# One gate chain for both sequences, an earlier second norm, and filling matmuls in the first three slots

### What does this kernel compute?

```python
x = x + _layernorm(attn(_layernorm(x)))      # gated delta rule
x = x + _layernorm(ffn(_layernorm(x)))       # 8 small experts, the best 2 per token

# in attn, x is the normalised input
beta = sigmoid(x @ w_b) * 2.0
g = -exp(A_log) * softplus(x @ w_a + dt_bias)
q, k, v = [causal_conv_silu(x @ w, conv) for ...]      # 4 taps
q, k = l2norm(q), l2norm(k)
# per head and token: S = S * exp(g); delta = (v - k.S) * beta; S += k delta^T; o = q.S
y = rms(o) * norm_w * silu(x @ w_g)
return y @ w_out
```

### Which lines change?

1. The gate of both sequences goes in one chain: sequence b's decays and betas are put on their own partitions (the weights lie behind 32 columns of zeros, and a shifted view of them moves the second sequence's outputs by 32), the matmuls of both add into one bank, and every step works on both. There is one store of 32 rows instead of two of 16.
2. `norm(1)` and both `n_ab` are issued in `FIRST_ORDER`, except for the fp16 parts of the second x, which go to slot 0. The first weight split comes ahead of the first x's passes on ACT.
3. `WARM` is filled: 89 fp16 products of constants (256 columns each), 25 in `FIRST_ORDER`, 40 in slot 0, 24 in slot 1. Those ahead of slot 1 multiply ones by ones in bank `bu`, those of slot 1 the identity by a mask in bank `cs`.
4. The orders of the first part and of slots 0, 1 and 2 are new. The steady and the closing orders are as they were.
5. `b_sel` of item 0 no longer waits for DVE's constants.

The core of the diff (of the tables only the first lines):

```diff
 SLOT_1_ORDER = """
-    s_q0 a_silu1.1 b_kT.1 k_out.1 b_E1.1 b_kk0.1 s_o.1 a_proj2.1 b_sq0.1 b_n0.1 b_ss.1 b_rc.1 b_w1.1 b_ev00.1 b_ev01.1
...
+    a_silu1.1 b_kT.1 k_out.1 b_sq0.1 k_mix.1 warm15.1 b_kk0.1 s_q0 b_n0.1 b_ss.1 s_ql0 warm16.1 warm17.1 b_E1.1 b_rc.1
...
 FIRST_ORDER = """
-    n_bn0 n_mv0 n_ve0 n_rs0 n_sh0 n_xn0 n_xq0 n_turn0 n_zero n_xT0 n_xU0 s_q0 n_scale n_xh0 s_ql0 s_q1 n_xl0 s_ql1 s_q2
...
+    n_zero n_bn0 n_mv0 s_q0 n_ve0 n_rs0 warm0 n_sh0 s_ql0 warm1 n_xn0 warm2 n_bn1 warm3 n_xq0 n_turn0 n_mv1 n_ve1 warm4
...
-WARM = {}
+WARM = {'warm0': 5, 'warm1': 5, 'warm2': 5, 'warm3': 5, 'warm4': 5, 'warm5': 4, 'warm6': 4, 'warm7': 4, 'warm8': 4, 'warm9': 4, 'warm10': 4, 'warm11': 4, 'warm12': 4, 'warm13': 4, 'warm14': 4, 'warm15': 3, 'warm16': 3, 'warm17': 3, 'warm18': 3, 'warm19': 3, 'warm20': 3, 'warm21': 3, 'warm22': 3}
...
+        def gate_inputs(b):
             if (yield f"n_ab{b}"):
                 s.need(pe, 0, f"n_xT{b}", f"n_xU{b}")
                 pe.wait_ge(s_ab, 16)
+                shifted = slice(QUAD * (1 - b), QUAD * (1 - b) + P)
                 for k in range(KT):
-                    ins = pe.matmul(ab[b][:], wab[:, k, :], xT[b][:, k, :], start=k == 0, stop=k == KT - 1)
+                    ins = pe.matmul(ps_b[:], wab[:, k, shifted], xT[b][:, k, :], start=b == 0 and k == 0,
+                                    stop=b == 1 and k == KT - 1)
...
-            if (yield f"g_abs{b}"):
-                s.need(act, 0, f"n_ab{b}")
-                s.need(act, b - 1, f"g_add{b - 1}")
...
+            if (yield "g_abs"):
+                s.need(act, 0, "n_ab1")
+                act.wait_ge(s_small, 16 * N_SMALL)
...
+            if (yield "g_th"):
+                s.need(act, 0, "g_max")
...
+        def store_decays():
+            s.need(sp, 0, "g_rows")
+            sp.dma_start(g_dram[:, :], rows[0:NB * H, :]).then_inc(s_row, 16)
...
-                    if i == 0:
-                        pool.wait_ge(s_set, N_SET)
...
+        def warm(lag_of, bank, weights, columns, *after):
+            for name in [name for name in lag_of if name in WARM]:
                 if (yield name):
-                    s.need(pe, NIT - 1, f"c_u{CH - 1}")
+                    s.need(pe, *after)
                     for _ in range(WARM[name]):
...
+                        pe.matmul(bank[:, 2 * DV:4 * DV], weights, columns, start=True, stop=True)
...
+        issue_slot(FIRST_LAG, [(norm(0), 0), (gate_inputs(0), 0), (warm(FIRST_LAG, bu, ones, ones_wide, -1), 0), (norm(1), 0), (gate_inputs(1), 0), (zeros_and_copies(), 0), (split(0), 0)])
...
-        store_decays(0)
+        store_decays()
```

More of the change, by code:

```diff
@@ L437, in build @@
         })
-        both = lambda *steps: [f"{step}{b}" for b in range(NB) for step in steps]
-        s.series("n_dve", both("n_bn", "n_mv", "n_ve", "n_sh", "n_xU", "n_xl"))
-        s.series("n_act", both("n_xn", "n_xT", "n_xh"))
-        s.series("n_pool", both("n_rs", "n_xq"))
-        s.series("n_pe", both("n_turn", "n_ab"))
-        s.series("g_act", both("g_abs", "g_exp", "g_th", "g_ln", "g_rows"))
-        s.series("g_dve", both("g_max", "g_add", "g_spt", "g_beta", "g_cums"))
-        s.series("g_pe", both("g_turn", "g_cum", "g_rmm"))
+        for b in range(NB):
+            s.series(f"n_dve{b}", [f"{step}{b}" for step in ("n_bn", "n_mv", "n_ve", "n_sh", "n_xU", "n_xl")])
+            s.series(f"n_act{b}", [f"{step}{b}" for step in ("n_xn", "n_xT", "n_xh")])
+            s.series(f"n_pool{b}", [f"{step}{b}" for step in ("n_rs", "n_xq")])
+        s.series("g_act", ["g_abs", "g_exp", "g_th", "g_ln", "g_rows"])
+        s.series("g_dve", ["g_max", "g_add", "g_spt", "g_beta", "g_cums"])
+        s.series("g_pe", ["g_turn", "g_cum", "g_rmm"])
         for name, n in (("s_q", 4), ("s_ql", 4), ("s_g", 2), ("s_gl", 2)):
@@ L712, in decay @@
[L712 to L723 removed]
+                each = alog[:].unsqueeze(1).unsqueeze(1).broadcast_to([P, CH, NB, H])
@@ new lines, in decay @@
+                s.done(dve.tensor_tensor(by_chunk, turned[:, :, 0], each, ALU.mult), "g_spt")
+            if (yield "g_beta"):
+                s.need(dve, 0, "g_turn")
+                for b in range(NB):
+                    ins = dve.tensor_scalar(tok(1)[:, b], of_items(turned[:, :, 1, b]), 1.0, None, ALU.add)
+                s.done(ins, "g_beta")
+            if (yield "g_cum"):
+                s.need(pe, 0, "g_spt", "g_beta")
+                s.done(pe.matmul(gt[:, 0:CH * NB * H], upper, rate[:], start=True, stop=True), "g_cum")
@@ new lines, in decay @@
+            if (yield "g_rmm"):
+                s.need(pe, 0, "g_spt")
+                for m in range(CH):
+                    ins = pe.matmul(gr[0:NB * H, m * P:(m + 1) * P], by_chunk[:, m].rearrange("p b r -> p (b r)"), upper,
+                                    start=True, stop=True)
+                s.done(ins, "g_rmm")
+            if (yield "g_cums"):
+                s.need(dve, 0, "g_cum")
+                sums = gt[:, 0:CH * NB * H].rearrange("p (x b r) -> p x b r", b=NB, r=H)
+                for b in range(NB):
+                    ins = dve.tensor_copy(tok(0)[:, b], of_items(sums[:, :, b]))
+                s.done(ins, "g_cums")
@@ L726, in build @@
+            if (yield "g_rows"):
+                s.need(act, 0, "g_rmm")
+                s.done(act.mul(rows[0:NB * H, :], gr[0:NB * H, :], -1.0), "g_rows")
+        def store_decays():
+            s.need(sp, 0, "g_rows")
+            sp.dma_start(g_dram[:, :], rows[0:NB * H, :]).then_inc(s_row, 16)
         s_wp, s_wd, s_wq, s_wa = [sem(n) for n in ("e_pe", "e_dve", "e_pool", "e_act")]
@@ L915, in decays @@
                         s.need(act, i, "b_sel")
-                        s.need(act, 0, f"g_cums{i % NB}")
+                        s.need(act, 0, "g_cums")
                         for u in range(4 * g, 4 * g + 4):
```

213 lines of the change are left out of this document (86 added, 127 removed).

### What did one profiled run look like?

How to read it: one execution, slowest core, us unless ns; L and a number is a source line. 1 busy time by engine, 2 the same in 40 slices (tenths; PEclk the granted TensorE clock), 3 DMA queues, 4 the chain that set the end, 5 groups by cost and what they waited for, 6 DMA issues and landing times.

```text
span 601.1 us, 18667 instructions; the slowest of 8 cores (596.7 to 601.1 us)
## 1 busy us (share of the span) xinstructions
PE 556.3 (93%) x5996; PEld 455.5 (76%) x5996; DVE 540.9 (90%) x1365; ACT 484.1 (81%) x1470; POOL 342.5 (57%) x500
## 2 busy tenths in 40 slices
PE   2766799999999999999999999999999999998996
PEld 1353568887878888888888888888888788887775
DVE  3756899999999999999999999999999899979898
ACT  3875789998989989898998899889998888865440
POOL 3204555756566656756575667656766474654851
PEclk9878899999999999999999999999999999999999
DMA  7041023102220303020302030203020300000001
GB/s 210 19 126 30 11 74 72 34 20 68 36 52 12 75 7 81 2 85 2 86 2 85 2 86 2 86 2 86 3 49 3 67 3 15 3 2 1 2 2 70
DMA packets 26287, 25.11 MB, mean 42 GB/s; under 512 B 2601, under 2 KB 21426, under 8 KB 26194
## 3 DMA queue, kind: packets, MB, share of 16 engines
q1 hardware_dynamic: 25154, 23.82, 15.6%
q10 hardware_dynamic: 1040, 0.10, 0.1%
HBM read 22.80 MB, written 1.11 MB: 40 GB/s over the span
## 4 chain that ended last, share of the span: by engine, by line
PE 71%; DVE 8%; issue 5%; ACT 5%; POOL 5%; DMA 4%; SPq 1%; POOLq 0%; DVEq 0%; ACTq 0%
PE ps_a L801 12%; PE ps_a L1233 6%; PE ps_b L943 6%; PE ps_a L975 5%; PE cs L1131 5%; PE co L1159 4%; PE b L1056 4%; PE bu L1093 3%; PE co L1158 3%; PE b L1041 3%; PE cs L1115 3%; PE cs L1146 3%; DMA wout<-in_w_out 3%; PE co L1206 2%; PE ps_b L959 2%
## 5 line engine op out<-in xcount | busy, mean ns | idle before, releaser
L816 DVE SCALAR_TENSOR_TENSOR cv<-ps_a,taps,cv 128x511 f32<-128x511 f32 (+2 forms) x192 | 142.0, 743 | 11.1 <-ACT cv L809 9.8
L1061 ACT CAST tt<-b 128x256 f16<-128x256 f32 x192 | 75.8, 395 | 21.0 <-PE b L1056 20.7
L1225 POOL TENSOR_TENSOR yT_lo<-yT,yT_hi 128x256 f16<-128x256 f32 x64 | 43.2, 676 | 81.5 <-ACT yT_hi L1218 81.5
L1049 DVE TENSOR_TENSOR m<-b,const 128x256 f16<-128x256 f32 x192 | 79.8, 415 | 10.4 <-PE b L1041 9.0
L1098 ACT CAST tt<-bu 128x256 f16<-128x256 f32 x192 | 76.2, 397 | 1.0 <-PE bu L1093 0.7
L809 ACT ACTIVATE cv<-ps_a,taps 128x512 f32<-128x512 f32 x64 | 44.2, 692 | 29.7 <-PE ps_a L801 29.7
L1041 PE MATMUL b<-tt,bhi 128*128 128x64 f16 x768 | 53.8, 193 | 7.4 <-ACT tt L1061 4.2
L987 DVE SCALAR_TENSOR_TENSOR bat<-ps_a,w,dec 128x256 f32<-128x256 f32 x128 | 53.1, 477 | 4.8 <-DVE w L865 2.9
L1003 POOL TENSOR_TENSOR tt<-bat,const 128x512 f16<-128x512 f32 x32 | 37.1, 1160 | 33.8 <-PE b L1079 33.8
L1056 PE MATMUL b<-m,tt 128*128 128x64 f16 x768 | 54.2, 193 | 0.9 <-DVE m L1049 0.8
L1093 PE MATMUL bu<-tt,m 128*128 128x64 f16 x768 | 53.9, 193 | 0.1
(11 more groups left out here) (295 smaller groups left out, 1832.9 us busy)
## 6 DMA issues: line engine op xcount, KB each, us to landing
grow<-g_scratch SPq DMA_DIRECT2D x32, 256.0 KB, 6.8
wqkv<-in_w_qkv SPq DMA_DIRECT2D x8, 512.0 KB, 7.4
gam<-g_scratch SPq DMA_DIRECT2D x32, 96.0 KB, 3.4
wgate<-in_w_gate SPq DMA_DIRECT2D x8, 256.0 KB, 5.2
wout<-in_w_out SPq DMA_DIRECT2D x8, 256.0 KB, 5.4
x_in<-in_x SPq DMA_DIRECT2D x4, 256.0 KB, 6.5
out_y<-e_hth SPq DMA_DIRECT2D x2, 256.0 KB, 2.0
const<-in_const SPq DMA_DIRECT2D x1, 448.0 KB, 9.7
```

The source lines that it names most:

```text
L816: s.done(dve.scalar_tensor_tensor(y[:, r:], ps[:, 0:T - r], tap[:, j, TAPS - 1 - r:TAPS - r], y[:, r:], ALU.mult, ALU.add), f"a_tap{j}{r}")
L1049: s.done(dve.tensor_tensor(half_of(m1[:, l, units(g), :], l, 0), half_bank(bank, l), half_of(mask[:, l, :].unsqueeze(1).broadcast_to([P, 4 ...
L1061: s.done(act.copy(even, half_bank(bank, l)), f"b_Ve{l}{g}")
```

### How long did it take before?

| | us |
|---|---|
| median of 3 runs | 602.89 (601.47 to 602.95) |
| profiled execution | 602.48 |
| its span, slowest core (core 0) | 601.1 |
| spans of the 8 cores | 596.7 to 601.1 |
| PE busy | 556.3 (93%) |
| DVE busy | 540.9 (90%) |
| ACT busy | 484.1 (81%) |
| POOL busy | 342.5 (57%) |

### What was predicted before the run?

The start was taken as latency-bound, a chain of single steps with matmuls at half clock. Gate 3.7, twelve projections 1.6, further clock 1.2 and orders 0 sum to 6.5 us: 602.5 to 596.0, range 590.5 to 601.

### Did it help?

Change in run time: -1.1%.

The changed kernel takes 595.49 us (median of four executions, 594.07 to 597.52), the kernel before, timed beside it, 602.47. The ratio is 0.9888, 95% interval 0.9861 to 0.9916: 1.1% faster, 7.0 us. The forecast of 596.0 us is met within about half a microsecond. Where the time came from is another matter, and most of what follows is about that.

The account below looks back on a forecast made before the run.

Parts of the forecast that it names:

- 3.7 for the gate: Start: joined, earlier gate brings the first scaling of the key products from 47.00 to 43.3, gaining 3.7 us.
- 0 for the orders: Slots 1 and 2: new orders taken as 0, with up to 8 us to gain in slot 1, 1 in slot 2.
- Filler and clock: 2.8: Start: filling matmuls keep the clock up, 1.6 us at the twelve projections plus 1.2 us further on.
- The 1.2 for key products and next projection: Slot 1: full clock there would give 2.4 us; half taken, 1.2, with bounds 0 and 2.4.
- The 1.6 for the twelve projections: Behind the first scaling: twelve projections at full clock, 2 x 1.30 us instead of 4.19, 1.6 less.
- The gate itself: Joined gate chain: 8.8 us instead of 10.7, starting at 22.8 instead of 28.74, rows ready at 31.6.
- The rule weighed in the prediction: Rival, gate's table loads: the removed load is worth 2.66 us, not 1.28; 594.6 us, chance 0.02.
- The filler on the path: Rival, TensorE: filler ahead of the key transpose and in slot 1 delays queued work; 611.5 us, chance 0.07.
- The low clock: Rival, start: clock stays low, gate ends 2.3 us later, nothing regained behind the first scaling; 600 us, chance 0.16.
- No change: Rival, item 0: old second sequence never on its path, its decays now come 4.5 us later; 602 us, chance 0.07.
- the 45 that the prediction itself named: Slot 1: a first scaling of the key products behind 45 us would show the forecast wrong; about 43 was expected.
- The rest follows unchanged: From slot 2 to the end: full pipeline, the 6.5 us shift passes through unchanged.

Follow-up runs that it names:

- e11: Kernel before with the 89 filling matmuls and new orders of slots 1 and 2, two gate chains and late second normalisation kept: 595.72 us, 0.9889.
- e9: Changed kernel with the old order of slot 1, its filler kept at like places, slot 2 in the new order: 599.87 us, 0.9961.
- e8: Changed kernel with the old order of slot 2 alone: 596.79 us, 0.9900.
- e2: Changed kernel with second input weights and first output weights loaded ahead of the decays' store: 595.30 us, 0.9868.
- e3: Changed kernel with 24 more filler products in the wait before slot 1's twelve projections: 595.66 us, 0.9879.
- e13: Changed kernel with earlier weight loads, 24 more filler products, second x loaded ahead of first input weights, weight splits behind both normalisations: 592.20 us, 0.9829.
- e1: Changed kernel without its 89 filling matmuls and nothing else changed: 600.02 us, 0.9958.
- e5: Kernel before with the second x normalised ahead of slot 0, two gate chains, no filling, old orders of slots 1 and 2: 605.30 us, 1.0053.

### Why the prediction came out as it did

The time is right (596.0 against 595.49), and so is the size of the shift at slot 2: 6.5 us forecast, and 74.8 to 68.5 on the latest core. The way to it is not: on the slowest core the gate is worth nothing instead of 3.7, orders and filler together are worth what the whole was to be (e11), and the errors cancel. That the time was met so closely is luck.

**The step that failed: the price of each part by itself, 3.7 for the gate and 0 for the orders.** The 3.7 us is the time from the first scaling at 47.00 to one forecast at 43.3, put down to the joined gate. By the prediction's own rows 2.8 of it need something else: it let the square follow the first exponentials directly, while before, from their end at 42.18 to the square at 45.00, a weight split, four more exponentials and the split of the output weights ran on ScalarE. To drop these is what slot 1's new order does, and with the old order they are there again, gate or no gate (e9). The scaling at 43.3 came on the mean of the cores (43.1), but it takes both parts: on top of the filler 0.3 for the gate without the order (e9), 0.4 for the orders without the gate (e11), 3.8 for both. The orders, mis-sized at 0 with "up to 8 to gain in slot 1" among the bounds, are worth 2.1 us alone, 2.5 on top of the filler, and slot 1's table 4.4 under the early gate. Slot 2's, put at 0 to 1, cannot be told from nothing (e8).

**Why none of the gate on the slowest core: the landing of the second x, and the clock behind it.** The prediction took one transfer of one core (9.4 us, there at 12.9) for all eight. On the cores of the changed kernel the statistics end at 12.8 to 15.4, in e2 and e3, which load in the same order up to there, as late as 16.8. The forecast gate at 22.8 lies in the middle of what came, 20.4 to 24.4, and so does the mask, forecast at 38.8 and on the mean at 38.7. But the time is that of the slowest core, and a chain that waits for two transfers ends with the later of them on the unluckiest core: there the mask starts at 41.55, and before the latest was at 41.73. On core 2 the late half cost twice, 1.7 us of it through matmuls at half clock. The 1.7 us that the gate still brings to the latest first scaling go to the projections at half clock. That an earlier landing carries through to the time is what e13 and its rows speak for; how the loss divides between the landing, the clock and the read-back is not shown.

**Filler and clock: 2.8.** Right in kind, low in size: 4.2 to 4.6 in all three pairs. The 1.2 for key products and next projection came in full, and more: they run at 1.00 on core 2 from 55 on. The 1.6 for the twelve projections came on cores 0, 1 and 5, where six take 1.47 in the chain, and not on core 2, where twelve take 4.45 after an idle wait of 3.16 us. The second 8 of its clock row is this stretch (0.50 from 47.8 to 51.2); the first is the gate's matmuls at half clock (17.1 to 20.5). The wait, which the prediction saw as a place for filler to hide in, was longer than the filler. Filling it (e3) brought the clock and no time; in the one execution traced the late landing stood ahead of it.

**The gate itself** went as worked out. From its first step at 24.40 to the ready rows at 32.73 it took 8.3 us, forecast 8.8; store and read-back 8.5 instead of 7.0; mask and exponentials 2.7 (2.6), square to scaling 2.0 (2.1). The one load left is seen here on core 2:

```profile
26.00 0.59 ACT L674 ACTIVATE e_hth<-ps_b 48x512 f32<-48x512 f32 x1
26.61 1.28 ACT L677 ACT_TABLE_LOAD   x1
27.91 0.63 ACT L677 ACTIVATE e_xf<-e_xf 48x512 f32<-48x512 f32 x1
```

The logarithm starts 1.30 after the load does. The rule weighed in the prediction, 2.66 us for a switch (the Trainium skill, "ScalarE: Activation LUTs", "What ACT_TABLE_LOAD costs"), would have it start at 29.27, so here the measurement decides against it, and that rival with it.

**The other rivals.** The filler on the path (611.5) did not come: slot 1's first key transposes stand at 37.1 to 41.1 us with it and at 39.0 to 41.8 without (e1). The low clock (600) is right for the projections of the slow cores and wrong for the rest. "No change", because item 0 now waits for both sequences, was given 0.07 at 602; its mechanism is what e5 shows (item 0's gate behind the second x, 3 us slower), and it is part of why the gate brings nothing on the slowest core. The scaling at 46.0 on core 2 is beyond the 45 that the prediction itself named as a sign against it.

**The rest follows unchanged:** nearly. From slot 3's key transposes on, the changed kernel's core 2 takes 498.5 us and core 0 498.3, core 0 of before 501.7. The last reads as chance: before, core 0 waited in its steady slots for the output weights (ScalarE's waits from 100 to 560 us: total, times, longest), and two of these slots took 31.9 and 32.1 us instead of 30.7; e13 has the same on its core 4. No run tests it. Core 0's row before:

```profile
ACT wout_hi L649 <- DMA wout<-in_w_out: 2.9, 3, 1.5
```

The prediction's core was the slowest of its execution for that reason, and its sum was made on it. On the latest core at that point (101.8, now 95.5) the start alone gives 6.3 of the 7.0 us.

### What carries over to other kernels?

On eight cores a term must be worked out for the slowest, so a transfer that a joined chain waits for needs its spread over cores, not one row; put the load that starts the longest chain ahead of those that have slack. When a sum gives a gain to one part of a change, check in the rows which instructions have to leave for it, and which part moves them: here it took the order table and the gate together. Filler in the waits of a start-up is worth measuring alone: of the parts that ran alone it brought most, and it is the simplest.

### What did the runs show of the hardware that was not expected?

- The same transfer, issued near 3.45 us in the same queue, let the statistics of the second x end at 12.8 to 15.4 us on the eight cores of one execution and at up to 16.8 in another; nothing in the program differs between the cores.
- A late transfer in the full pipeline was not absorbed. Output weights that took 5.9 and 6.2 us to land held ScalarE for 1.2 and 1.5 us, and the slot grew by as much (core 0 before). In the fastest version (e13) this is what is left on its core 4, which began its gate at 20.8 and yet ended at 590.3:

```profile
ACT wout_hi L645 <- DMA wout<-in_w_out: 2.8, 2, 1.4
```

- The power on GpSimd that normalises the second x, on four values in each partition, took 1.80 us on core 0 before and 1.12 on core 5 of the changed kernel. Why was not tried.
